# Token lists built chunk by chunk inside the mixer, in place of one routing stage between mixer and experts

### What does this kernel compute?

```python
def reference(...):
    mod = (_silu(L0_c) @ L0_wmod).reshape(L0_c.shape[0], 6, 1, -1)
    sa, ca, ga, sb, cb, gb = ...
    h = _layernorm(x, axis=-1) * (1 + ca) + sa
    x = x + ga * mixer(h, ...)                # projection, conv, scan over time, gate, norm, projection
    h = _layernorm(x, axis=-1) * (1 + cb) + sb
    return x + gb * experts(h, ...)

def experts(hidden_states, gate_w, gate_b, w_gate, b_gate, w_up, b_up, w_down, b_down):
    x = hidden_states.reshape(-1, 512)
    logits = x @ gate_w.T + gate_b            # 2048 x 32
    topk_logits, topk_idx = jax.lax.top_k(logits, 4)
    topk_weight = jax.nn.softmax(topk_logits, axis=-1)
    flat_idx = topk_idx.reshape(-1)
    order = jnp.argsort(flat_idx)             # rows grouped by expert
    xt, gid = jnp.repeat(x, 4, axis=0)[order], flat_idx[order]
    gate = jnp.minimum(ragged_dot(xt, w_gate, group_sizes) + b_gate[gid], 7.0)
    up = jnp.clip(ragged_dot(xt, w_up, group_sizes) + b_up[gid], -7.0, 7.0)
    outs = ragged_dot((up + 1.0) * gate * sigmoid(1.702 * gate), w_down, group_sizes) + b_down[gid]
    return sum_over_k(outs[argsort(order)] * topk_weight)
```

### What was edited?

The kernel now keeps a list of token numbers for each expert in HBM (`list_d`, 640 blocks of 128 numbers, 16 blocks to an expert and eight experts' worth of spare ones). For each chunk, in the mixer, VectorE makes the one-hot of the choices, TensorE ranks the chosen tokens within their expert (a new product `rank` in step 5 of chunk c+2), VectorE works out the destinations, and GpSimd writes 4 x 128 token numbers with four indirect DMAs. The mixer's loop has two steps more. After the mixer only the counts, the slots' expert numbers and the tables are made; one indirect DMA gathers a block of a list for each slot, and one transpose turns it into the slot table. The softmax weights of the first 12 chunks are made in the mixer, those of the last 4 in the routing stage. The zeros of `acc_d[1]` and of the spare rows are written from the steps before the mixer's first chunk, and `zs[0]`'s first writer waits for them. The first expert's weights are asked for at the start of the routing stage; the second's and third's stay behind the token weights.

```diff
@@ -49,12 +49,15 @@
 UT = 2 * P
 STEPS = 2 * NG
 TRIO = 3
-ALL_STEPS = range(-STEPS, CHUNKS * NG + NG + 4)
+ALL_STEPS = range(-STEPS, CHUNKS * NG + NG + 6)
 CHANNEL_STEPS = {3: [0], 4: [1, 2], 5: [3, 4], 6: [5, 6], 7: [7], 8: [8], 10: [9]}
 GATE_STEPS = {11: [0], 12: [1, 2], 13: [3, 4], 14: [5, 6], 15: [7]}
-LEFT_NEXT = ("cb", "inter", "ss", "sum", "u", "lg", "dt", "cum", "cumT")
+LEFT_NEXT = ("cb", "inter", "ss", "sum", "u", "lg", "rank", "dt", "cum", "cumT")
 TURN_STEPS = {9: [0], 10: [1], 11: [2], 12: [3], 15: [4]}
 CONST = 20
+BLOCKS = (EXP + 8) * (NT * P // P)
+EARLY_TOK = 12
+EARLY_STEP = (CHUNKS - 2) * NG + 2
 
 
 def ahead_at(n):
@@ -91,6 +94,8 @@
         names += [("h2T", c - 2)]
     if a == 3 and c > 1:
         names += [("lg", c - 2)]
+    if a == 5 and c > 1:
+        names += [("rank", c - 2)]
     if a == 2 and 0 < c <= CHUNKS:
         names += [("wo", c - 1, 1), ("sum", c - 1)]
...
@@ -413,6 +446,23 @@
                 for n in ALL_STEPS:
                     c, a = divmod(n, NG)
                     u, s = divmod(n, STEPS)
+                    if n == -4:
+                        sp.wait_ge(s_blank, 1)
+                        sp.dma_start(list_d.rearrange("(p a) j -> p (a j)", p=P), blank).then_inc(s_listed, 16)
+                    if -8 <= n < -4:
+                        if n == -8:
+                            sp.wait_ge(s_fill, 4)
+                            sp.dma_start(h2_d[NT * P:, :], zero[:, 0:TOK]).then_inc(s_zero, 16)
+                            for i in range(2):
+                                sp.dma_start(acc_d[i][NT * P:, :], zero[:, 0:HID]).then_inc(s_zero, 16)
+                        b = n + 8
+                        sp.dma_start(acc_d[1][b * SEQ:(b + 1) * SEQ, :].rearrange("(q p) d -> p q d", p=P),
+                                     zero[:, 0:HID].rearrange("p (o d) -> p o d", o=1)
+                                     .broadcast_to([P, NQ, HID])).then_inc(s_zero, 16)
+                    if n == CHUNKS * NG + 2:
+                        sp.wait_ge(s_tok, TOPK)
+                        sp.dma_start(h2_d[0:EARLY_TOK * P, HID:TOK].rearrange("(t p) e -> p t e", p=P),
+                                     tok_w).then_inc(s_tok_in, 16)
                     if -13 <= n <= -10:
                         if n == -10:
                             sp.wait_ge(s_mod, 2)
@@ -458,6 +508,7 @@
                             residual(c)
                             if c % NQ == 0:
                                 mod_load(c // NQ)
+                sp.wait_ge(s_tok_in, 16)
                 sp.wait_ge(s_sx, 16 * CHUNKS)
                 sp.wait_ge(s_sh, 16 * CHUNKS)
 
...
@@ -600,6 +651,14 @@
                         pe.wait_ge(s_h2, u + 1)
                         for k in range(KH):
                             last = nc.tensor.transpose(t[:, k * P:(k + 1) * P], h2[:, k * P:(k + 1) * P], ident[:, :])
+                    elif kind == "rank":
+                        if u == 0:
+                            pe.wait_ge(s_fill, 4)
+                        pe.wait_ge(s_chosen, u + 1)
+                        last = nc.tensor.matmul(t[:, 0:EXP], before_b[:, :], chosen[:, :], start=True, stop=(u == 0))
+                        if u:
+                            pe.wait_ge(s_count, u)
+                            last = nc.tensor.matmul(t[:, 0:EXP], ones_b[:, :], count[:, :], start=False, stop=True)
                     else:
...
@@ -838,6 +902,41 @@
                 pool.wait_ge(s_mod, 2)
                 nc.gpsimd.memset(xdt[1][:, :, HD:], 0.0).then_inc(s_pads, 1)
 
+                pool.wait_ge(s_const, 5)
+                nc.gpsimd.tensor_tensor(before_b[:, :], upto[:, :], ident[:, :], ALU.subtract).then_inc(s_fill, 1)
+                nc.gpsimd.memset(ones_b[:, :], 1.0).then_inc(s_fill, 1)
+                nc.gpsimd.memset(zero, 0.0).then_inc(s_fill, 1)
+                nc.gpsimd.iota(iota_e[:, :], pattern=[[1, EXP]], base=0, channel_multiplier=0,
+                               allow_small_or_imprecise_dtypes=True).then_inc(s_fill, 1)
+                nc.gpsimd.iota(blank, pattern=[[0, BLOCKS // P], [1, P]], base=NT * P, channel_multiplier=0,
+                               allow_small_or_imprecise_dtypes=True).then_inc(s_blank, 1)
+                link(nc.gpsimd.iota(token[:, :], pattern=[[P, NT]], base=0, channel_multiplier=1,
+                                    allow_small_or_imprecise_dtypes=True))
+                link(nc.gpsimd.iota(slot_p[:, :], pattern=[[1, 1]], base=-LAG, channel_multiplier=1,
+                                    allow_small_or_imprecise_dtypes=True))
+
+                def list_tokens(c):
+                    if c == 0:
+                        pool.wait_ge(s_listed, 16)
+                    pool.wait_ge(s_dest, c + 1)
+                    for k in range(TOPK):
+                        pool.indirect_dma_start(list_d.rearrange("b (j o) -> (b j) o", o=1),
+                                                bass.IndirectOffsetOnAxis(dest[:, c % 4, k:k + 1], 0),
+                                                token[:, c:c + 1], None).then_inc(s_spread[c % 4], 16)
+
+                def token_weights():
+                    pool.wait_ge(s_wts, 1)
+                    pool.wait_ge(s_g, 2 * (CHUNKS - 2))
+                    link(nc.gpsimd.tensor_tensor(hot_w, hot[:, 0:EARLY_TOK * TOPK, :],
+                                                 b3(ev.rearrange("p t k -> p (t k)"), EXP), ALU.mult))
+                    of_rank = hot_w.rearrange("p (t k) e -> p t k e", k=TOPK)
+                    now = tok_w
+                    nc.gpsimd.tensor_tensor(now, of_rank[:, :, 0, :], of_rank[:, :, 1, :], ALU.add).then_inc(s_tok, 1)
+                    for k in range(2, TOPK):
+                        pool.wait_ge(s_tok, k - 1)
+                        nc.gpsimd.tensor_tensor(now, now, of_rank[:, :, k, :], ALU.add).then_inc(s_tok, 1)
+                    pool.sem_inc(s_tok, 1)
+
                 def carries(u):
                     for p in range(5):
                         pool.wait_ge(s_conv, 2 * (5 * (u - 1) + p + 1))
@@ -902,6 +1001,8 @@
                                                 b3(ee[u % 2][:, 0, q * HEADS:(q + 1) * HEADS], HD), ALU.mult).then_inc(s_xw, 1)
 
                 for c in range(-1, CHUNKS + 1):
+                    if c >= 3:
+                        list_tokens(c - 3)
                     if c >= 0 and c % 2 == 0 and c // 2 + 1 < UNITS:
                         carries(c // 2 + 1)
                     if c in later:
@@ -916,6 +1017,10 @@
                         norm2(c - 1)
                     if c + 1 < CHUNKS:
                         chunk_inputs(c + 1)
+                    if c == CHUNKS - 1:
+                        token_weights()
+                for c in range(CHUNKS - 2, CHUNKS):
+                    list_tokens(c)
 
             @block.vector
             def _(dve):
...
                     dve.wait_ge(s_th, at + 1)
+                    if u == 0 and p == 0:
+                        dve.wait_ge(s_zero, 16 * (BATCH + 3))
                     t = filled(dve, tile)
                     reads(tile, nc.vector.scalar_tensor_tensor(
                         out=zs[u % 2][:, 2 * p:2 * p + 2, :].rearrange("p i t -> p (i t)"),
@@ -1125,6 +1232,36 @@
                         was_read(dve, name)
                         link(nc.vector.max(tv[:, u, :], lg[:, :]))
                         link(nc.vector.max_index(ti[:, u, :], tv[:, u, :], lg[:, :]))
+                        now = hot[:, TOPK * u:TOPK * (u + 1), :]
+                        if u == 0:
+                            dve.wait_ge(s_fill, 4)
+                        else:
+                            dve.wait_ge(s_dest, u)
+                            filled(dve, ("rank", u - 1))
+                            dve.wait_ge(s_count, u)
+                        link(nc.vector.tensor_copy(topf[:, :], ti[:, u, 0:TOPK]))
+                        link(nc.vector.tensor_tensor(now, iota_e[:, :].rearrange("p (o e) -> p o e", o=1)
+                                                     .broadcast_to([P, TOPK, EXP]), b3(topf[:, :], EXP), ALU.is_equal))
+                        link(nc.vector.tensor_reduce(lg[:, :], now.rearrange("p k e -> p e k"), AX.X, ALU.add))
+                        nc.vector.tensor_copy(chosen[:, :], lg[:, :]).then_inc(s_chosen, 1)
+                    elif kind == "rank":
+                        if u + 1 < CHUNKS:
+                            filled(dve, ("sum", u + 1))
+                        reads(name, nc.vector.tensor_tensor(rank_e, hot[:, TOPK * u:TOPK * (u + 1), :],
+                                                            t[:, 0:EXP].rearrange("p (o e) -> p o e", o=1)
+                                                            .broadcast_to([P, TOPK, EXP]), ALU.mult))
+                        was_read(dve, name)
+                        link(nc.vector.tensor_reduce(rank[:, :], rank_e, AX.X, ALU.add))
+                        if u >= 4:
```

(151 more changed lines are left out.)

112 lines of the change are left out of this document (46 added, 66 removed).

### What did one profiled run look like?

How to read it: one execution, slowest core, us unless ns; L and a number is a source line. 1 busy time by engine, 2 the same in 40 slices (tenths; PEclk the granted TensorE clock), 3 DMA queues, 4 the chain that set the end, 5 groups by cost and what they waited for, 6 DMA issues and landing times. The chain is left out here.

```text
span 1366.3 us, 21082 instructions
## 1 busy us (share of the span) xinstructions
PE 1182.3 (87%) x6583; PEld 715.7 (52%) x6583; DVE 869.8 (64%) x1629; ACT 618.4 (45%) x1329; POOL 466.0 (34%) x424
## 2 busy tenths in 40 slices
PE   5869998989989899999897447999999999999960
PEld 3636665666656656666554234445444444444430
DVE  3768778698687986978866483444444444444435
ACT  1566766757668576685665122222222222222210
POOL 4120341333323323142243222444444444444430
PEclk8979999999999999999997657999999999999985
DMA  6623322342224322342210267968897998755549
GB/s 210 223 67 102 80 86 70 106 117 63 80 76 122 90 69 86 87 111 64 79 42 33 85 238 295 325 143 242 258 354 218 314 292 235 182 96 95 91 80 368
DMA packets 101380, 204.12 MB, mean 149 GB/s; under 512 B 17517, under 2 KB 56703, under 8 KB 96275
## 3 DMA queue, kind: packets, MB, share of 16 engines
q1 hardware_dynamic: 77240, 148.07, 32.3%
q0 software_dynamic: 18848, 46.02, 16.0%
q10 hardware_dynamic: 5179, 8.61, 1.7%
HBM read 162.50 MB, written 40.17 MB: 148 GB/s over the span
## 5 line engine op out<-in xcount | busy, mean ns | idle before, releaser
L1664 PE MATMUL bank<-wr,xT 128*128 x672 | 303.0, 594 | 0.2 <-issue 0.2
L526 PE MATMUL bank<-hT,wring 128*128 128x256 f32 x1152 | 279.4, 394 | 8.3 <-ACT cv L706 5.7
L526 PEld LDWEIGHTS bank<-hT,wring 128*128 128x128 f32 x1152 | 219.6, 197 | 47.6 <-issue 11.1
L1622 POOL DMA_INDIRECT acc_d<-yo,idx x82 | 130.2, 1588 | 242.1 <-DVE yo L1753 242.1
L1664 PEld LDWEIGHTS bank<-wr,xT 128*128 128x128 f32 x672 | 127.8, 191 | 160.3 <-issue 160.3
L1731 DVE TENSOR_TENSOR gu<-bank,br 128x512 f32<-128x512 f32 x84 | 58.1, 692 | 219.8 <-PE bank L1664 219.8
L759 ACT ACTIVATE M<-bank 128x512 f32<-128x512 f32 x256 | 139.1, 600 | 102.3 <-PE bank L486 102.2
L1713 ACT ACTIVATE at<-bank 128x256 f32<-128x256 f32 x83 | 31.9, 384 | 338.3 <-PE bank L1671 338.3
L1183 DVE TENSOR_TENSOR M<-M,cbm 128x1024 f32<-128x1024 f32 x128 | 167.3, 1307 | 26.0 <-ACT M L764 24.8
L1680 PE MATMUL bank<-wr,at 128*128 x328 | 154.3, 593 | 0.0
L764 ACT ACTIVATE M<-M 128x512 f32<-128x512 f32 x256 | 148.3, 640 | 0.0
(11 more groups left out here) (244 smaller groups left out, 1647.0 us busy)
## 6 DMA issues: line engine op xcount, KB each, us to landing
wr<-in_wexp SPq DMA_DIRECT2D x32, 1536.0 KB, 9.3
wring<-in_w_in SPq DMA_DIRECT2D x72, 512.0 KB, 4.3
br<-in_bexp SPq DMA_DIRECT2D x32, 512.0 KB, 11.0
acc_d<-zero SPq DMA_DIRECT2D x1, 4352.0 KB, 13.6
x_in<-in_x SPq DMA_DIRECT2D x8, 512.0 KB, 4.0
x<-in_x SPq DMA_DIRECT2D x16, 256.0 KB, 3.1
acc_d<-x2g SPq DMA_DIRECT2D x16, 256.0 KB, 4.6
h_d<-h SPq DMA_DIRECT2D x16, 256.0 KB, 2.7
```

Source lines behind the costliest of these rows:

```text
L526: last = nc.tensor.matmul(t[:, side * UT:(side + 1) * UT], w[:, k, side * P:(side + 1) * P], hT[:, k, :], start=(k == 0), stop=(k == KH - 1))
L1622: pool.indirect_dma_start(acc_d[s % 2], rows(s), yo[s % 4][:, :], None, compute_op=ALU.add).then_inc(scattered[s % 2], 16)
L1664: product = nc.tensor.matmul(GUB[c][:, :], xT[c][:, k * P:(k + 1) * P], part(wr, rings[u + LAG], k * 2 * FF, 2 * FF), start=(k == 0), stop ...
```

### How long did it take before?

| | before |
|---|---|
| time, median of 3 runs | 1370.24 us |
| lowest of the 3 runs | 1368.18 us |
| profiled execution, its own time | 1368.04 us |
| span of its profile | 1366.3 us |
| PE busy in the span | 1182.3 us (87%) |
| DVE busy in the span | 869.8 us (64%) |
| POOL busy in the span | 466.0 us (34%) |
| granted TensorE clock, mean | 0.929 of full speed |
| PE busy from 60 to 785 us (mixer) | 639.10 of 725.00 us |
| DVE busy from 60 to 785 us | 549.90 of 725.00 us |
| PE busy from 900 to 1320 us (experts) | 419.82 of 420.00 us |
| DMA engines busy, 0 to 60 us | share 0.67, 235 GB/s |

### Faster or slower?

The kernel now needs 1.4% more time.

| | before | after |
|---|---|---|
| median of the runs | 1371.88 us (4 runs) | 1389.96 us (4 runs) |
| profiled execution, its own time | 1368.04 us | 1392.42 us |
| span of its profile | 1366.3 us | 1390.7 us |
| granted TensorE clock, mean | 0.929 | 0.919 |

The ratio is 1.0144, 95% interval 1.0122 to 1.0166: the kernel became 1.4% slower. One execution of before took 6677 us and is left out of the ratio; the median of the other three is 1370.24 us, so the difference of the medians is 19.7 us.

What follows compares the result with a forecast made beforehand. PE was taken as the bound: experts fill it, and in the mixer it runs in order, short of slack. 1370 - 25 + 17 + 3 + 2 gave 1367 us, taken as 1364 for hidden work, range 1347 to 1388.

Steps and rivals of the forecast that it cites:

- 25 us back from routing: Between mixer and experts: first gather near 801 us in place of 826.35, a gain of 25 us off the end.
- 17 and 3 us in the mixer: Mixer: 17 us for one-hot, its reduce and two copies on 16 chunks together with the rank's readers; tail: 3 us.
- 2 in start-up: Start-up: zeroing 4.3 MB may delay loads by 0 to 4 us; 2 us entered the sum.
- the rank's readers in the mixer: Mixer, VectorE: another 1.1 us a chunk, falling where DVE has gaps; counted as 0 to 6 us.
- The lowering of 1367 to 1364: Whole kernel: part of DVE's addition may hide behind other waits, so 1364 us was taken in place of 1367.
- The new block: Routing: a dozen short operations, a perhaps slow cast, an indirect gather, a transpose and a copy, about 14 us in all.
- opens about 8 us later: Mixer's close: some 3 us of short operations and four indirect issues at 1.0 us; routing block opens near 787 us.
- The one-hot behind the logits: Mixer: one-hot, reduce and two copies, about 1.1 us on each of 16 chunks, 16 to 18 us, nearly all on PE's path.
- List writes, forecast nothing in the mixer: Mixer, GpSimd: 64 list writes take 4 us a chunk on an engine busy a third of the time; nothing counted.
- the DMA engines are 67% busy: Start-up: the engines' load while 4.3 MB of zeros are written; loads may be delayed by 0 to 4 us.
- Experts, forecast unchanged: Behind the first gather: experts fill PE, so what the 47 us before it loses comes off the end one for one.

### Why was the prediction wrong?

It forecast 1364 us within 1347 to 1388, from a sum of 1367; the kernel takes 1389.96. It expected 25 us back from routing against 17 and 3 us in the mixer and 2 in start-up. In the profiles it is 19.5 back, against 26.4 in the mixer, 14.1 in start-up and 3.3 in the experts. The term furthest off is start-up (12 us), then the rank's readers in the mixer (11 us too low, where the one-hot was put 7 us too high) and routing (5.5 us). The lowering of 1367 to 1364, for work hidden behind other waits, went the wrong way.

**The main cause of the measured outcome.** The close and the routing give back 19.5 us (from the last index search to the first gather 28.4 us in place of 47.9), and this is less than what the mixer and the start-up pay: 26.4 us in the mixer (21.5 up to chunk 13's index search, 4.9 in the tail) and 14.1 us in the start-up. The mixer pays because the one-hot and the ranking stand on VectorE there, ahead of blocks `M` that PE waits for: with the rank product and its readers left out (list writes being out already), 13.9 of the 21.5 us went away; with the one-hot and its three neighbours alone added to the kernel before, 7.8 us came; leaving out the list writes took away 1.1. Of the 21.5 us, 12.0 are PE idle time and 9.5 are PE busy time. The start-up pays for the zeros: with the same 4 MB written some 35 us later, 13.4 of its 14.1 us went away (the price varies: five kernels with early zeros have 198.4 to 206.2 us up to the first index search, three without them 188.7 to 191.0).

**Routing and close, forecast 25 us back, measured 19.5.** The new block was sized well, 14 us forecast and 15.2 measured. The step that failed is that the block "opens about 8 us later". It opens 13.2 us after the last index search in place of 0.7, since behind the fourth list write 5.55 us pass before any engine enters the next block. Without the list writes the way from the last index search to the first gather is 10.2 us shorter, which is the four issues and that gap. What fills the 5.55 us is open.

**Mixer, forecast 17 and 3 us, measured 26.4 (21.5 and 4.9 in the tail).** The total was 6 us short, and its division was wrong. The one-hot behind the logits was put at 16 to 18 us, "nearly all of it on PE's path"; alone it costs 7.8 us up to chunk 13's index search and 2.3 in the tail, and this although one of its four operations, the 128x32 cast, took 0.72 us in the median against 0.18 at best. The reading rested on one wait of 3.25 us right behind the logits, in a late chunk, and was carried over to all 16. In the kernel before, none of the first 12 chunks has such a wait: at least 16 us pass between the index search and PE's next wait for `M`, which comes behind the softplus of every second chunk:

```profile
274.32 0.18 DVE L1127 FIND_INDEX8 ti<-tv,lg 128x8 uint32<-128x32 f32 x1
...
292.68 0.65 PE L504 MATMUL bank<-M,xdt 128*32 128x128 f32 x16 [1.70 <-DVE M L1183]
298.64 0.64 PE L504 MATMUL bank<-M,xdt 128*32 128x128 f32 x16 [1.17 <-DVE M L1183]
```

The other failed step is that the rank's readers "fall where DVE has gaps": they, with the product, were the dearest part, 13.9 us. VectorE has idle time, but it waits for the product itself (0.86 us in the chunk looked at) and the readers (0.81 us) push back the `M` that PE waits for behind the softplus. PE's wait there was 3.62 us in a chunk with the rank and 2.04 without. Over the stretch the rank brought 12.5 us of PE busy time (25 small new matmuls among it), with the granted clock at 0.94 in place of 0.97, and 1.4 us of idle time. No term of the forecast had a clock in it.

**List writes, forecast nothing in the mixer: right.** They keep GpSimd busy for 57 us of this stretch (239.6 against 183.0 us without them), and without them it is 1.1 us shorter.

**Start-up, forecast 0 to 4 us, measured 14.1.** The failed step is reading "the DMA engines are 67% busy" as room for 4.3 MB, at 0 to 4 us. Behind the zeros on the same queue stands the store of the decay rows, which has to land before they are loaded back. That took 13.4 us in place of 2.1, and 2.2 with the zeros moved; PE waited 8.5 us in one piece for such rows. The Trainium skill, page "DMA: Bandwidth & Descriptors", section "Queues, rings and completion order", says that on each DMA engine the descriptors of one issuing engine are taken in ring order; by that rule a small store waits out the large ones ahead of it, and the trace agrees, with 13.4 against 2.2 us. The DMA engines were also full then (share 1.00 from 40 to 60 us), and no run tells the one from the other.

**Experts, forecast unchanged, measured 3.3 us longer.** All changed kernels show 542.3 to 543.4 us from the first gather to the end against 539.95, the one too that only adds four operations to the mixer (542.84). So it is neither the lists nor the gather; the cause is open.

**What stays open.** Moving the one-hot and the rank to steps where VectorE waits for PE made the kernel slower by 12 us, and reading the product a step later didn't make it faster (5 us slower, within the noise). These show that neither place helps, but not which would; how much of the cost is due to the place and how much to the amount of VectorE's work was not separated. Nor is it known why the clock fell behind some waits and not behind others of the same length. The tail's 4.9 us were not taken apart further than that 4.1 remain without list writes.

### What carries over to other kernels?

Work taken out of a stage in which one thing runs at a time, and put into a pipeline where two engines hold each other up, isn't free just because the engine shows idle time: ask what the other engine waits for next behind the new place, which buffer the new product holds and until when, and whether the longer wait lowers the clock. Before a wait seen in one chunk is charged to all of them, look for it in the others. Before a bulk write is put into a quiet stretch, look at what small transfer that has a reader stands behind it on the same queue; here the same zeros cost 13 us in one place and under 1 us some 35 us later. Add the close of the block to the price of transfers issued last.

### What did the runs show of the hardware?

- A VectorE operation on 128x32 bf16 with two inputs took 0.17 us at one place and 2.37 us at another; in the second, GpSimd ran a 128x1024 operation with two inputs that began 0.01 us before and took 2.34 us. A plain copy of the same 128x32 bf16 tile took 2.34 us in the same place, beside the same GpSimd operation. The Trainium skill, page "GPSIMD Engine Reference", section "Specifications", names contention for the shared SBUF interfaces with VectorE instructions that are in a 2-port perf mode or have two SBUF inputs; by that rule, the trace agrees, 0.17 against 2.37 us.
- Sixteen head products took 0.64 us behind a wait of 2.04 us and 1.08 us behind one of 3.62. Behind waits of 2.66 us they took 0.64 at one place of the kernel after (410.20 us) and 1.08 at another (592.04 us). In the mixer's stretch the granted clock was 0.96 before, 0.97 without the rank and 0.94 with it.
- Behind the last of the four indirect writes at the mixer's end 5.55 us passed before the next block opened; without the writes the next block opened 0.6 us after VectorE's last destination.
